# Routed experts in half tiles: two streams of 128 tokens with a weight buffer each

**Trace summary.** How to read it: one execution, slowest core, us unless ns; L and a number is a source line. 1 busy time by engine, 2 the same in 40 slices (tenths; PEclk the granted TensorE clock), 3 DMA queues, 4 the chain that set the end, 5 groups by cost and what they waited for, 6 DMA issues and landing times.

```text
span 1344.6 us, 33066 instructions
## 1 busy us (share of the span) xinstructions
PE 1243.1 (92%) x12066; PEld 883.3 (66%) x12066; DVE 885.5 (66%) x1627; ACT 535.9 (40%) x848; POOL 406.6 (30%) x472
## 2 busy tenths in 40 slices
PE   4888889999578998999999999999999999999995
PEld 2444445455266676777777777777777777777773
DVE  5888989999689687455555555444444444447886
ACT  2777788898544221222222222222222222222220
POOL 4557666666373000111111111111111111005554
PEclk9888999999658999999999999999999999999998
DMA  5674546556286111633535536452545421277766
GB/s 193 225 230 172 175 167 219 192 193 220 96 276 225 64 48 63 227 126 109 211 117 173 188 115 201 142 198 104 162 171 169 164 62 62 65 249 221 224 196 189
DMA packets 103407, 221.95 MB, mean 165 GB/s; under 512 B 12337, under 2 KB 12849, under 8 KB 103345
## 3 DMA queue, kind: packets, MB, share of 16 engines
q1 hardware_dynamic: 92144, 184.41, 40.1%
q0 software_dynamic: 11200, 36.71, 8.9%
HBM read 228.26 MB, written 66.06 MB: 219 GB/s over the span
## 4 chain that ended last, share of the span: by engine, by line
PE 73%; DVE 12%; issue 5%; DMA 4%; POOL 3%; ACT 1%; DVEq 1%; SPq 0%; ACTq 0%; POOLq 0%
PE PS L1469 41%; PE PS L1488 21%; DVE negm L897 5%; PE PS L1457 3%; PE PS L1304 3%; PE PS L1338 2%; DMA qB<-negT 2%; PE PS L1324 1%; DMA xnd<-xhl 1%; POOL xhl L623 1%; DVE xn L883 1%; POOL whl L583 1%; DVE wst L926 1%; DVE rec L910 1%; PE PS L1352 1%
## 5 line engine op out<-in xcount | busy, mean ns | idle before, releaser
L1488 PE MATMUL PS<-wb,ghl 128*128 128x512 f16 x1296 | 291.4, 382 | 6.0 <-issue 3.2
L1469 PE MATMUL PS<-uhl,wb 128*128 128x256 f16 x2592 | 293.3, 273 | 2.1 <-DVE uhl L1152 2.1
L1469 PE MATMUL PS<-xT,wb 128*128 128x256 f16 x2592 | 291.8, 273 | 1.1 <-DVE xT L1142 1.1
L1469 PEld LDWEIGHTS PS<-xT,wb 128*128 128x128 f16 x2592 | 253.4, 98 | 30.7 <-issue 1.2
L1469 PEld LDWEIGHTS PS<-uhl,wb 128*128 128x128 f16 x2592 | 252.2, 98 | 31.4 <-DVE uhl L1152 2.4
L1488 PEld LDWEIGHTS PS<-wb,ghl 128*128 128x128 f16 x1296 | 127.3, 98 | 150.1 <-issue 10.4
L638 POOL COPY ixr<-idx 128x2 int32 x38 | 7.0, 184 | 604.0 <-PE PS L1457 478.4
L803 ACT ACTIVATE sl<-PS,bb 128x256 f32<-128x256 f32 x216 | 90.7, 471 | 209.5 <-PE PS L1469 209.5
L897 DVE TENSOR_REDUCE negm<-PS 128x8 f16<-128x1024 f32 x128 | 155.3, 1213 | 25.0 <-PE PS L1304 24.2
L1159 DVE TENSOR_TENSOR g<-sl,u 128x512 f32<-128x512 f32 x108 | 74.6, 691 | 146.9 <-ACT sl L803 146.9
L794 ACT ACTIVATE u<-PS,bb 128x256 f32<-128x256 f32 x216 | 90.7, 471 | 195.6 <-PE PS L1469 160.1
(11 more groups left out here) (159 smaller groups left out, 1389.2 us busy)
## 6 DMA issues: line engine op xcount, KB each, us to landing
wb<-wsc SPq DMA_DIRECT2D x126, 1024.0 KB
wst<-in_wall SPq DMA_DIRECT2D x32, 768.0 KB, 5.8
wsc<-whl SPq DMA_DIRECT2D x32, 768.0 KB, 4.2
ysl<-yb SPq DMA_DIRECT2D x46, 512.0 KB
bd<-in_bdown SPq DMA_DIRECT2D x42, 256.0 KB
X<-in_x SPq DMA_DIRECT2D x8, 1024.0 KB, 6.6
qB<-qT SPq DMA_DIRECT2D x32, 256.0 KB, 2.6
xnd<-xhl SPq DMA_DIRECT2D x32, 256.0 KB, 2.9
```

The costliest lines, as they stand in the source:

```text
L1469: ins = pe.matmul(bank[:, hf, (m % 2) * TT:(m % 2 + 1) * TT], wb[:, par, l, k, w, m * P:(m + 1) * P], rhs(x, k), start=(n == 0), stop=(n = ...
L1488: ins = pe.matmul(PS[2][:, t, :], ghl[:, x, k, t * P:(t + 1) * P], wb[:, par, 2, k, w, :], start=(n == 0), stop=(n == len(TERMS) - 1))
```

**Timings so far.**

| | before |
|---|---|
| time, median of 3 (lowest to highest) | 1347.14 us (1344.82 to 1349.19) |
| the profiled execution: time, span | 1346.42 us, 1344.6 us |
| TensorE matmuls: busy, share, count | 1243.1 us, 92%, 12066 |
| VectorE, ScalarE, GpSimd busy | 885.5, 535.9, 406.6 us |
| mean granted TensorE clock | 0.958 |
| chain that ended last: TensorE, VectorE | 73%, 12% |
| up and gate layers (L1469) in that chain | 41% |
| down layer (L1488) in that chain | 21% |

**Computes.**

```python
x = x + jnp.tanh(g_xattn[0]) * _L0_xattn_ref(_layernorm(x), ctx_512, ctx_512)   # 32 query heads, 8 kv heads
x = x + jnp.tanh(g_ffn[0]) * _moe_forward(_layernorm(x), ...)

# _moe_forward
gate = (xt @ Wr + br) / TEMP
_, ids = jax.lax.top_k(gate + gate_bias, 2)
probs = softmax(gate at ids, -inf elsewhere)
u = jnp.einsum('nh,ehi->eni', xt, Wup) + bup[:, None, :]
g = jax.nn.silu(jnp.einsum('eni,eij->enj', u, Wgate) + bgate[:, None, :]) * u
eo = jnp.einsum('enj,ejh->enh', g, Wdown) + bdown[:, None, :]
out = jnp.einsum('ne,enh->nh', probs, eo)
su = xt @ Wsu + bsu                                  # the shared expert
out = out + (silu(su @ Wsg + bsg) * su) @ Wsd + bsd
```

**Modification.** Experts' tokens are rounded up to 128, which gives 70 half tiles of 128 slots. The first 35 are one stream and the last 35 another; a routed tile is one half tile of each, and a weight buffer belongs to a stream. Tiles of the shared expert go through the same code with one buffer for both halves. Up and gate now run per half of the tokens and no longer per half of the features, and the evacuations follow that split. The biases get two slots a stream.

```diff
-SLOT_TILES = NB * P * 2 // TT + E_R - 1
+R_COLS = NB * 2 + E_R - 1
+SLOT_TILES = R_COLS // 2
...
-        bb = sb("bb", [P, 2, 2, KT], F32)
-        bd = sb("bd", [P, 2, HID], F32)
+        bb = sb("bb", [P, 2, 2, 2, KT], F32)
+        bd = sb("bd", [P, 2, 2, HID], F32)
...
+        def buffer(kind, par, t):
+
+            return t if kind == "routed" else par
...
+        def weight_loads(kind, half, par):
+
+            return {"early": 1, "routed": 2 * half + par - SH_A + 2, "late": SLOT_TILES + 2}[kind]
...
             def store_y(i, par):
                 sp.wait_ge(S["y_ready"], 2 * i + 2)
                 sp.dma_start(ysl[bass.ds(i * TT, TT), :].rearrange("(t p) c -> p t c", p=P), yb[:, par, :, :]).then_inc(y_out[par], 16)
 
+            slots = ysl[SH_A * TT:SH_B0 * TT, :].rearrange("(t j p) c -> j p t c", t=2, p=P)
+
+            def store_slots(i, par):
+
+                sp.wait_ge(S["y_ready"], 2 * i + 2)
+                sp.dma_start(slots[bass.ds(i - SH_A, 1)].rearrange("o p t c -> (o p) t c"), yb[:, par, :, :]).then_inc(y_out[par], 16)
...
-            def turn(i, par, cond2, cond3, xb=None):
-
-                e2 = expert(i + 2)
-                k2 = cond2(i + 2)
-                if cond3 is not None:
-                    e3 = expert(i + 3)
-                    k3 = cond3(i + 3)
-                sp.wait_ge(S["l2_done"], 2 * i + 2)
-                load_layer(1, e2, par, k2)
-                if xb is not None:
-                    load_x(i + 2, par, xb)
-                if cond3 is not None:
-                    sp.wait_ge(S["l1_done"], 2 * i + 4)
-                    load_layer(0, e3, 1 - par, k3)
-                sp.wait_ge(S["l3_done"], 2 * i + 2)
-                load_layer(2, e2, par, k2)
-                store_y(i, par)
-                load_bias(e2, par, k2)
+            def turn(i, par):
+
+                j = i - SH_A
+                e1, c1 = experts(j + 1), others(j + 1, 1)
+                for t in range(2):
+                    sp.wait_ge(S["l2_done"], 2 * i + t + 1)
+                    load_layer(1, e1[t], t, c1[t])
+                e2, c2 = experts(j + 2), others(j + 2, 1)
+                for t in range(2):
+                    sp.wait_ge(S["l1_done"], 2 * i + t + 3)
+                    load_layer(0, e2[t], t, c2[t])
+                for t in range(2):
+                    sp.wait_ge(S["l3_done"], 2 * i + t + 1)
+                    load_layer(2, e1[t], t, c1[t])
+                store_slots(i, par)
+                b2 = others(j + 2, 2)
+                for t in range(2):
+                    load_bias(e2[t], par, t, b2[t])
...
-            def up_out(i, par, n_loads):
-                for hf in range(2):
-                    act.wait_ge(S["l1_done"], 2 * i + hf + 1)
...
-                    for m in range(2 * hf, 2 * hf + 2):
-                        ins = act.activation(u32[:, par, m, :], PS[0][:, hf, bass.ds((m % 2) * TT, TT)], ACT.Identity,
-                                             bias=bb[:, par, 0, m:m + 1], scale=1.0 / WS)
+            def up_out(i, par, kind, half):
+                for t in range(2):
+                    s = bias_slot(kind, t)
+                    act.wait_ge(S["l1_done"], 2 * i + t + 1)
...
+                    for m in range(KT):
+                        ins = act.activation(u32[:, par, m, t * P:(t + 1) * P], PS[0][:, t, m * P:(m + 1) * P], ACT.Identity,
+                                             bias=bb[:, par, s, 0, m:m + 1], scale=1.0 / WS)
...
-            def feature_layer(l, bank, rhs, i, par, n_loads, free, done):
-
-                pe.wait_ge(wl_in[l][par], 16 * n_loads)
-                for hf in range(2):
-                    need(pe, free, 2 * i - 1 + hf)
-                    for m in range(2 * hf, 2 * hf + 2):
+            def feature_layer(l, bank, rhs, i, par, kind, half, free, done):
+
+                for t in range(2):
+                    j = buffer(kind, par, t)
+                    if t == 0 or kind == "routed":
+                        pe.wait_ge(wl_in[l][j], 16 * weight_loads(kind, half, par))
+                    need(pe, free, 2 * i - 1 + t)
+                    for m in range(KT):
                         for n, (w, x, k) in enumerate(TERMS):
-                            ins = pe.matmul(bank[:, hf, (m % 2) * TT:(m % 2 + 1) * TT], wb[:, par, l, k, w, m * P:(m + 1) * P],
-                                            rhs(x, k), start=(n == 0), stop=(n == len(TERMS) - 1))
+                            ins = pe.matmul(bank[:, t, m * P:(m + 1) * P], wb[:, j, l, k, w, m * P:(m + 1) * P],
+                                            rhs(x, k)[:, t * P:(t + 1) * P], start=(n == 0), stop=(n == len(TERMS) - 1))
                     ins.then_inc(done, 1)
```

More of the change, by code:

```diff
@@ L105, in program @@
         prb = sb("prb", [P, 2, NB], F32)
-        etab = sb("etab", [P, N_TILES], I32)
-        chg = sb("chg", [P, N_TILES], I32)
+        etab = sb("etab", [P, 2, SLOT_TILES], I32)
+        chg = sb("chg", [P, 2, 2, SLOT_TILES], I32)
         tok = sb("tok", [P, NB], F32)
@@ L122, in program @@
         i8 = sb("i8", [P, 2, 8], I32)
-        it = sb("it", [P, SLOT_TILES], F32)
-        ef = sb("ef", [P, 2, SLOT_TILES], F32)
+        it = sb("it", [P, R_COLS], F32)
+        ef = sb("ef", [P, 2, R_COLS], F32)
         with ExitStack() as second:
@@ L200, in program @@
         wl_in = [[sem(f"wl_in{l}{j}") for j in range(2)] for l in range(3)]
-        bi_in = [sem(f"bi_in{j}") for j in range(2)]
+        bi_in = [[sem(f"bi_in{j}{s}") for s in range(2)] for j in range(2)]
         xs_in = [sem(f"xs_in{j}") for j in range(2)]
@@ L254, in number @@
             return 2 * half + par
[L257 to L268, removed]
-                return xg_in, 32 * (half - SH_A // 2 + 1)
-            late = isinstance(half, int) and half < SH_A // 2 or shared == "early"
-            return xs_in, 32 * (half + 1 if late else half - SLOT_TILES // 2 + 1)
@@ new lines, in bias_slot, with bias_loads, tokens @@
+        def bias_slot(kind, t):
+            return t if kind == "routed" else 0
+        def weight_loads(kind, half, par):
+            return {"early": 1, "routed": 2 * half + par - SH_A + 2, "late": SLOT_TILES + 2}[kind]
+        def bias_loads(kind, half, par, t):
+            return {"early": 1, "routed": half - SH_A // 2 + 2 - t, "late": SLOT_TILES // 2 + 3 - par}[kind]
+        def tokens(kind, half, par):
+            if kind == "routed":
+                return xg_in, 32 * (half - SH_A // 2 + 1)
+            return xs_in, 32 * (half + 1 if kind == "early" else half - SLOT_TILES // 2 + par)
@@ new lines, in stored, with over_tiles, pair @@
+        def stored(kind, half, par):
+            return (SH_B0 + 1) // 2 - par if kind == "late" else half
+        def over_tiles(eng, tile):
+            def pair(half, kind):
+                tile(half, 0, kind, kind)
+                tile(half, 1, kind, kind)
+            pair(0, "early")
+            with eng.Fori(1, SH_A // 2 - 1) as h:
+                pair(h, "early")
+            tile(SH_A // 2 - 1, 0, "early", "early")
+            tile(SH_A // 2 - 1, 1, "early", "routed")
+            with eng.Fori(SH_A // 2, SH_B0 // 2) as h:
+                pair(h, "routed")
+            tile(SH_B0 // 2, 0, "routed", "late")
+            tile(SH_B0 // 2, 1, "late", "late")
+            with eng.Fori(SH_B0 // 2 + 1, N_TILES // 2) as h:
+                pair(h, "late")
+            tile(N_TILES // 2, 0, "late", None)
@@ L359, in _, with expert, other @@
             over_batches(sp, body)
[L360 to L365, removed]
+            def expert(j, t):
+                return sp.value_load(etab[0:1, t, bass.ds(j, 1)], min_val=0, max_val=E_R - 1)
+            def other(j, t, back):
+                return {"cond": sp.value_load(chg[0:1, back - 1, t, bass.ds(j, 1)], min_val=0, max_val=1)}
             def load_layer(l, e, par, cond):
@@ L369, in load_layer, with load_bias @@
                              wsc.rearrange("(e k) l p r -> e l p k r", k=KT)[bass.ds(e, 1), l].rearrange("o p k r -> (o p) k r"), **cond).then_inc(wl_in[l][par], 16)
[L371 to L374, removed]
+            def load_bias(e, par, s, cond):
+                sp.dma_start(bb[:, par, s, :, :].rearrange("p l k -> p (l k)"),
+                             a["bcol"][bass.ds(e, 1)].rearrange("o p r -> (o p) r"), **cond).then_inc(bi_in[par][s], 16)
+                sp.dma_start(bd[:, par, s, :], a["bdown"][bass.ds(e, 1), :].to_broadcast([P, HID]), **cond).then_inc(bi_in[par][s], 16)
             def store_y(i, par):
@@ L446, in yes, with experts, others @@
-            def yes(i):
-                return always
-            sp.wait_ge(S["phaseC"], 1)
[L450 to L454, removed]
+            def experts(j):
+                return [expert(j, t) for t in range(2)]
+            def others(j, back):
+                return [other(j, t, back) for t in range(2)]
+            def turn(i, par):
[15 more added lines that the diff above has]
```

(201 more changed lines are left out.)

38 lines of the change are left out of this document (15 added, 23 removed).

**Effect.** The kernel now needs 1.6% less time.

The changed kernel takes 1326.43 us (median of four runs, 1322.4 to 1332.71) where the kernel before takes 1346.34 us (four runs, the one made beside it included). The ratio is 0.9842, with a 95% interval of 0.9815 to 0.9868: about 20 us faster, inside the forecast range, but half of the 38 us that were forecast. With 2% as the margin this is "the same", to which the forecast gave a chance of 0.04. The profiled execution took 1329.93 us, with a span of 1328.2 us.

The account below looks back on a forecast made before the run. The prediction took TensorE to bound the kernel where the change acts. From 1347 us it took 50 for three tiles, added 10 for short matmuls and 2 for late weights and sync turns: 1309 us, range 1293 to 1332.

Parts of the forecast that it names:

- the same: Whole kernel: outcome of neither faster nor slower, given a chance of 0.04 beside 0.84 for faster and 0.12 for slower.
- three routed tiles fewer: Routed stage: three of the 38 routed tiles go, 16.6 us each, saving 50 us on TensorE's path.
- The pace of short matmuls: Up and gate layers: 192 matmuls at 55.6 ns take 10.7 us against 10.5, about 10 us more in all.
- The way to a slower kernel: Up and gate layers: short matmuls take 66 ns each, 112 us more in 51 tiles, about 1409 us; slower had chance 0.12.
- the tile time of the middle: All 51 tiles: priced from the stretch from 800 to 1100 us, where a tile takes 16.6 us on TensorE.
- late weights and longer turns of the sync engine: Weight loads, one buffer a stream: 2 us allowed for late weights and the sync queue's longer turns.
- a layer's new weights: Weight buffers of the streams: a layer's new weights have over 11 us until their next use.
- The evacuations of ScalarE: Each tile: 16 of 128 columns instead of 8 of 256 at 471 ns, fitting under the next layer's 5.2 us.

**Why the prediction held, and which term was mis-sized.**

The main cause of the gain is the one that was forecast: three routed tiles fewer. Each took 16.55 us on a TensorE that was never idle, so 49.7 us go away. With two routed tiles added to the changed kernel, its routed tiles took 16.8 to 16.9 us each, and 33.6 of the 48.4 us by which its span grew are theirs; the rest is one longer wait for weights and longer stops in the last tiles. And against the kernel before with its matmuls cut to the same 128 columns (1382.6 us, 38 routed tiles) the changed kernel is 56 us faster, of which three tiles of 16.8 us are 50.4.

The pace of short matmuls was forecast from the transposes, 55.6 ns. It measured 55.8 ns in the up and gate layers, 96 matmuls in 5.36 us. A tile grew by 0.24 us, and 50 tiles by some 12 us; 10 were forecast. The way to a slower kernel, 66 ns apiece from the busy time of the transposes, did not come about: busy time counts the tail of the last matmul of a group, and start spacing does not. The Trainium skill, TensorE: Matmul & The Clock Gate, section "Back-to-back issue gap", gives N/2.4 + 2.5 ns as the isolated gap at full clock, 55.8 ns for 128 columns, and the trace agrees (55.8 ns). The same section has about 81 ns per matmul for a sustained stream of 128 columns with weight loads; the trace differs, with 55.8 ns held over 192 in a row.

The step of the prediction that failed is that the tile time of the middle was taken for all 51 tiles, with only 2 us allowed for late weights and longer turns of the sync engine. The last tiles of the shared expert, where the routed results are gathered row by row, measured otherwise. In six of them TensorE stood idle four times within the up layer (holes of 0.2 to 0.5 us), and in two of the six it then ran at a granted clock of 1.2 instead of 2.4 GHz. These six cost some 16 us: five of them took 97.98 us instead of 84.0, and the up layer of the sixth 7.28 us instead of 5.36. That is the larger part of the gain that went missing. No term of the forecast stood for it; the time still fell inside the range because the range was wide, and the slowest of the four runs, 1332.71 us, is just outside.

Three runs bear out the cause. With only the matmuls of the old kernel cut to 128 columns it took 1382.6 us instead of 1346.5, and these holes appeared: beside the gathers, short matmuls suffice. With the shared tiles alone put back to 256 columns the changed kernel took 1316.2 us instead of 1326.4, and the holes were gone with the gathers still running. With short matmuls kept and the gathers replaced by plain transfers of the same size it took 1311.8 us, and the holes were gone, at a higher rate of transfers (226 against 188 GB/s). So the holes need both: the gathers, and a TensorE that takes twice as many instructions for the same columns. In time they follow the gathers: in the changed kernel the first hole of a tile opens 3.1 to 3.4 us after GpSimd began a group of four. The two together do not always make a hole: in the routed tiles GpSimd gathers the tokens, two gathers a tile, beside matmuls of 128 columns, and TensorE has no such hole there. Between which parts of the chip the two collide stays open.

The remaining terms are small. One wait of 1.2 us for the loads of the second routed tile fits the 2 us allowed; it ended 0.2 us after the sync queue issued them, so the queue's turn was late. The forecast gave a layer's new weights over 11 us; with two more routed tiles one load held TensorE up for 4.5 us, so that room is not always there. One wait for tokens in the last part cost 1.5 us, and the first tiles of the profiled execution some 3 us more than before. Of the 50 us for three tiles, 12 for the pace, 16 for the holes and some 6 for these leave about 16; the profiled spans, 1344.6 and 1328.2 us, differ by 16.4. The evacuations of ScalarE, 368 ns for 128 columns against 471 ns for 256, stayed hidden under the next layer, as forecast.

**What to carry to other kernels.**

Take the price of a tile from the stretch where it runs: a tile time from the middle of a loop does not hold in the part where other queues work beside it. Halving the columns of a matmul is cheap in pace (55.8 against half of 109.2 ns) but doubles the instructions that TensorE must be fed, so look at the places where other engines and queues work beside it. Where only some tiles need the small shape, the others are better left at the large one: with the shared tiles at 256 columns about 10 us came back.

**What the runs showed of the hardware that was not expected.**

Groups of four indirect gathers issued by GpSimd left TensorE idle, with nothing that the profile shows being waited for, for up to 1.2 us at a time while it ran matmuls of 128 columns. In the changed kernel, in the one before with its matmuls cut to 128 columns and in the one with two more tiles, the first of these stops began 3.1 to 3.4 us after the group did. With 256 columns, or with plain transfers at 226 GB/s, TensorE had none of them.

Conditional loads that are skipped show no packets, yet they seem to be in the count of HBM reads. The changed kernel issues 222 weight loads of 1 MB instead of 126 and 74 bias loads of 256 KB instead of 42, most of them skipped; its packets fell from 221.95 to 200.60 MB, while the HBM reads on the profile's page rose from 228.26 to 335.87 MB, by 108 MB. The 128 more loads would be 109 MB.
